# Cross-attention: the maxima of a row go round three PSUM banks, the score products round two

## The edit

The banks of the maxima go from two (4, 5) to three (4, 5, 2), counted through from row to row: 16 heads leave a remainder of 1 by three, and `par` is the row's number by three. TensorE waits for the maximum of three heads back, not two. In return the score products have two banks, 0 and 1, and a slot's mask product waits for the exponential two slots back, not three. The order on every engine stays.

```diff
         def max_bank(row, par, hd):
 
-            return (2, 6)[hd % 2] if is_row(row, 0) else 4 + hd % 2
+            return (2, 6)[hd % 2] if is_row(row, 0) else (4, 5, 2)[(HEADS * par + hd) % 3]
...
-                    if hd >= 2:
-                        pe.wait_ge(s2["smax"], HEADS * n + hd - 1)
-                    pe.matmul(bank[max_bank(n, hd)][0:T, 0:S2E], ...
+                    freed = 2 if is_row(n, 0) else 3
+                    if hd >= freed:
+                        pe.wait_ge(s2["smax"], HEADS * n + hd - freed + 1)
+                    pe.matmul(bank[max_bank(n, par, hd)][0:T, 0:S2E], ...
...
-                pe.wait_ge(s2["exp"], SLOTS * b + q + 1)
+                pe.wait_ge(s2["exp"], SLOTS * b + q + 2)
                 flags = flagk[:, par, q // HPB, :].unsqueeze(1).broadcast_to([KP, HPB, T])
-                pe.matmul(bank[q % 3][0:KP, 0:GT], negbig[:], flags, ...
+                pe.matmul(bank[q % 2][0:KP, 0:GT], negbig[:], flags, ...
```

More of the change, by code:

```diff
@@ L381, in heads_at, with max_bank @@
             return range(n, n + MAXIMA[q][place])
-        def max_bank(row, hd):
-            return (2, 6)[hd % 2] if is_row(row, 0) else 4 + hd % 2
+        def max_bank(row, par, hd):
+            return (2, 6)[hd % 2] if is_row(row, 0) else (4, 5, 2)[(HEADS * par + hd) % 3]
         def over_rows(mask):
@@ L1118, in row_max @@
                             pe.wait_ge(s["h1"], G + n - 2)
-                    if hd >= 2:
-                        pe.wait_ge(s2["smax"], HEADS * n + hd - 1)
-                    pe.matmul(bank[max_bank(n, hd)][0:T, 0:S2E], head(qst[par][0:ROWS], hd), pair(kst[par][0:ROWS], hd // 2), start=True, stop=True).then_inc(s2["max_ps"], 1)
+                    freed = 2 if is_row(n, 0) else 3
+                    if hd >= freed:
+                        pe.wait_ge(s2["smax"], HEADS * n + hd - freed + 1)
+                    pe.matmul(bank[max_bank(n, par, hd)][0:T, 0:S2E], head(qst[par][0:ROWS], hd), pair(kst[par][0:ROWS], hd // 2), start=True, stop=True).then_inc(s2["max_ps"], 1)
             def transpose_max(t, par):
@@ L1133, in mask_scores @@
                     pe.wait_ge(s2["flags"], b + 1)
-                pe.wait_ge(s2["exp"], SLOTS * b + q + 1)
+                pe.wait_ge(s2["exp"], SLOTS * b + q + 2)
                 flags = flagk[:, par, q // HPB, :].unsqueeze(1).broadcast_to([KP, HPB, T])
-                pe.matmul(bank[q % 3][0:KP, 0:GT], negbig[:], flags, start=True, stop=False, skip_group_check=True)
+                pe.matmul(bank[q % 2][0:KP, 0:GT], negbig[:], flags, start=True, stop=False, skip_group_check=True)
             def score(t, par, q, i):
                 n = HPB // 2 * (q % HPB) + i
-                mm = pe.matmul(bank[q % 3][0:KP, cols(i, 2 * T)], pair(kst[par], n)[:, cols(q // HPB, KP)], both(qst[par], n), start=False, stop=True, skip_group_check=True)
+                mm = pe.matmul(bank[q % 2][0:KP, cols(i, 2 * T)], pair(kst[par], n)[:, cols(q // HPB, KP)], both(qst[par], n), start=False, stop=True, skip_group_check=True)
                 if i == HPB // 2 - 1:
@@ L1642, in exponentials @@
                 act.wait_ge(s2["pv_done"], done + 1)
-                nc.scalar.activation(pr[q % PROBS][:].rearrange("k i q -> k (i q)"), bank[q % 3][0:KP, 0:GT], ACT.Exp, scale=1.0 / HD ** 0.5).then_inc(s2["exp"], 1)
+                nc.scalar.activation(pr[q % PROBS][:].rearrange("k i q -> k (i q)"), bank[q % 2][0:KP, 0:GT], ACT.Exp, scale=1.0 / HD ** 0.5).then_inc(s2["exp"], 1)
             def copy_pv(t, par):
@@ L2172, in maxima @@
                     wait_apart(dve, s2["max_ps"], HEADS * n + hd + 1)
-                    nc.vector.tensor_tensor_reduce(out=junk[:, hd % 2, :], in0=bank[max_bank(n, hd)][0:T, 0:S2], in1=biasq[:, par, :], scale=1.0, scalar=-3e38,
+                    nc.vector.tensor_tensor_reduce(out=junk[:, hd % 2, :], in0=bank[max_bank(n, par, hd)][0:T, 0:S2], in1=biasq[:, par, :], scale=1.0, scalar=-3e38,
                                                    op0=ALU.add, op1=ALU.max, accum_out=head(smax, hd).unsqueeze(1)).then_inc(s2["smax"], 1)
```

## What the kernel has to compute

```python
def _L0_xattn_ref(query, key, value, mask, wq, wk, wv, w_out):
    Q = split(jnp.einsum('bsd,ed->bse', query, wq))      # 32 x 16 x 112 x 16
    K = split(jnp.einsum('bsd,ed->bse', key, wk))        # 32 x 16 x 375 x 16
    V = split(jnp.einsum('bsd,ed->bse', value, wv))
    scores = jnp.einsum('bhqd,bhkd->bhqk', Q, K) / np.sqrt(hd)
    scores = jnp.where(mask[:, None, :, :] == 1, jnp.float32(-1000000000.0), scores)
    attn = jax.nn.softmax(scores, axis=-1)
    out = jnp.einsum('bhqk,bhkd->bhqd', attn, V)
    return jnp.einsum('bsd,ed->bse', out.transpose(0, 2, 1, 3).reshape(B, Sq, D), w_out)
```

## Where the time went without the edit

| | before |
|---|---|
| time, median of 3 runs | 1368.1 us (1367.13 to 1369.63) |
| span of the profiled execution | 1383.5 us |
| PE busy | 1274.6 us, 92% |
| DVE busy | 911.0 us, 66% |
| ACT busy | 647.8 us, 47% |
| maxima on DVE, L2173 | 512 pieces, 543 ns each |
| exponentials on ACT, L1643 | 384 pieces, 546 ns each |

### One profiled run, no edit

How to read it: one execution, slowest core, us unless ns; L and a number is a source line. 1 busy time by engine, 2 the same in 40 slices (tenths; PEclk the granted TensorE clock), 3 DMA queues, 4 the chain that set the end, 5 groups by cost and what they waited for, 6 DMA issues and landing times. The chain is left out here.

```text
span 1383.5 us, 34559 instructions
## 1 busy us (share of the span) xinstructions
PE 1274.6 (92%) x11122; PEld 1146.3 (83%) x11122; DVE 911.0 (66%) x2932; ACT 647.8 (47%) x1524; POOL 509.4 (37%) x709
## 2 busy tenths in 40 slices
PE   5899999999979889999999999999999987999994
PEld 4888988988978778888888888888888876888883
DVE  4685585674664567777776777777777666655548
ACT  3544334344333244555555555555555563555540
POOL 3242241242242332443344334433444361333335
PEclk9999999999999899999999999999999999999997
DMA  8599400000000254555555555455546243333359
GB/s 197 129 231 243 116 0 0 0 0 0 0 22 12 74 151 106 149 132 128 138 130 127 131 136 135 119 132 136 137 122 161 63 127 97 106 101 100 103 136 248
DMA packets 131263, 151.39 MB, mean 109 GB/s; under 512 B 41108, under 2 KB 111109, under 8 KB 131157
## 3 DMA queue, kind: packets, MB, share of 16 engines
q1 hardware_dynamic: 124436, 134.55, 40.0%
q0 software_dynamic: 6160, 15.69, 3.3%
q10 hardware_dynamic: 576, 0.07, 0.0%
HBM read 79.27 MB, written 45.82 MB: 90 GB/s over the span
## 5 line engine op out<-in xcount | busy, mean ns | idle before, releaser
L2173 DVE CUSTOM_DVE_ANT_0 junk<-psum,biasq 112x375 f32<-112x375 f32 x512 | 272.0, 543 | 131.5 <-issue 109.7
L1643 ACT ACTIVATE pr<-psum 125x448 f32<-125x448 f32 x384 | 206.0, 546 | 79.3 <-PE psum L1141 73.5
L1141 PE MATMUL psum<-qst,kst 97*125 97x224 f32 x768 | 223.2, 351 | 0.0
L1121 PE MATMUL psum<-kst,qst 96*112 96x376 f32 x512 | 185.8, 375 | 15.1 <-DVE smax L2173 14.6
L1141 PEld LDWEIGHTS psum<-qst,kst 97*125 97x125 f32 x768 | 145.3, 189 | 6.7
L1136 PE MATMUL psum<-flagk,negbig 125*125 125x448 bf16 x384 | 138.1, 360 | 0.0
L715 POOL TENSOR_TENSOR rs<-rs,neg_half 112x1 f32<-112x1 f32 x32 | 18.2, 570 | 302.4 <-DVE rs L2086 302.4
L1121 PEld LDWEIGHTS psum<-kst,qst 96*112 96x112 f32 x512 | 88.6, 177 | 44.1 <-DVE smax L2173 40.0
L839 POOL DMA_INDIRECT routed_y<-yb,yrow x61 | 58.6, 961 | 122.8 <-ACT yb L1820 115.2
L1155 PE MATMUL psum<-pr,vaug 125*32 125x112 f32 x3072 | 94.5, 263 | 0.0
L1155 PEld LDWEIGHTS psum<-pr,vaug 125*32 125x32 f32 x3072 | 70.8, 110 | 15.6 <-issue 11.1
(11 more groups left out here) (319 smaller groups left out, 3525.7 us busy)
## 6 DMA issues: line engine op xcount, KB each, us to landing
kst<-khi SPq DMA_DIRECT2D x64, 376.0 KB, 4.4
routed_h<-in_route_pad SPq DMA_DIRECT2D x6, 3640.0 KB
kst<-klo SPq DMA_DIRECT2D x32, 376.0 KB, 6.1
ctxT<-in_ctxT SPq DMA_DIRECT2D x32, 375.0 KB
hblk<-routed_h SPq DMA_DIRECT2D x61, 130.0 KB
qst<-qhi SPq DMA_DIRECT2D x128, 56.0 KB, 2.2
stage<-in_e SPq DMA_DIRECT2D x21, 256.0 KB, 3.8
maskq<-in_mask SPq DMA_DIRECT2D x32, 164.1 KB
```

The costliest lines, as they stand in the source:

```text
L1121: pe.matmul(bank[max_bank(n, hd)][0:T, 0:S2E], head(qst[par][0:ROWS], hd), pair(kst[par][0:ROWS], hd // 2), start=True, stop=True).then_in ...
L1141: mm = pe.matmul(bank[q % 3][0:KP, cols(i, 2 * T)], pair(kst[par], n)[:, cols(q // HPB, KP)], both(qst[par], n), start=False, stop=True, s ...
L1643: nc.scalar.activation(pr[q % PROBS][:].rearrange("k i q -> k (i q)"), bank[q % 3][0:KP, 0:GT], ACT.Exp, scale=1.0 / HD ** 0.5).then_inc(s ...
L2173: nc.vector.tensor_tensor_reduce(out=junk[:, hd % 2, :], in0=bank[max_bank(n, hd)][0:T, 0:S2], in1=biasq[:, par, :], scale=1.0, scalar=-3e ...
```

## A guess before measuring

The prediction took TensorE to bound the cross-attention, waiting almost only for VectorE's maxima. A gain of 20 us less a price of 8 us made 12 us, 0.9%: 1356 us, range 1343 to 1368.

## On the chip

About level: a run takes 0.49% less time than it did.

| | before | after |
|---|---|---|
| median of 20 runs | 1370.1 us | 1362.5 us |
| ratio, 95% interval | | 0.9951 (0.9943 to 0.9958) |
| span of the profiled execution | 1383.5 us | 1363.0 us |

The kernel is 0.49% faster, about 7 us, where 12 us were forecast. The two profiled spans differ by 20.5 us, and one of them misleads: none of the 20 timed runs of the kernel before lasts longer than 1372.6 us, so its profiled execution, at 1383.5 us, was an unusual one. A second trace of it was therefore taken (first experiment).

The account below looks back on a forecast made before the run.

Parts of the forecast that it names:

- TensorE sets the pace of the cross-attention: Cross-attention: TensorE busy 196 of 200 us, VectorE 146, ScalarE 110, at full granted clock; a row takes about 20 us.
- A third bank gives 0.7 us a row, 20 us in all: TensorE's waits for VectorE's maxima: a release one maximum sooner removes most, 0.7 us a row, 20 us in all.
- 24.2 us of waits in 20 rows: Cross-attention, 400 us: TensorE's weight loads for the maxima sat idle 83 times, 24.2 us in all.
- The price is 8 us, two waits of 0.1 to 0.2 us in every row: Score products, slots 11 and 1: mask products wait for the exponential two slots back, giving back 0.25 us a row.
- its second wait: Slot 1's mask product, load at 695.42, would wait 0.1 to 0.2 us for the exponential of slot 11.
- The rival, a loss at 1375 us: Cross-attention: maxima stalls mostly hidden, four row-end slots at ScalarE's pace lose 0.15 us each; slower by over 0.2%: 0.12.

Follow-up runs that it names:

- first experiment: The kernel before, with no edit, run again for a second trace: 1371.6 us, span of the profiled execution 1369.5 us.

## Review

### Why the direction was right and the size wrong

**The main cause.** The changed kernel is some 7 us faster (1362.5 beside 1370.1 us; 7.6 by the medians, 6.7 by the ratio), as the difference of two effects that were measured apart. With the score products alone on two banks the kernel took 1376.8 us, 6.8 above the 1370.0 us of the kernel before beside it. With the third bank of the maxima on top, which is the changed kernel, it took 1362.5 us: the shorter wait for the maxima is worth 14 us by the medians, 13 by the ratios (1.0047 less 0.9951 of 1370). With the three banks in place but the shorter wait given to one maximum of sixteen, it took 1377.5 us, so it is the wait that pays.

**TensorE sets the pace of the cross-attention.** Right: at full granted clock, two waits of some 0.16 us that were taken from it came off a row (18.96 to 18.63 us). Its busy time is no measure of that. The 196 of 200 us that the forecast read came from the unusual execution; a second trace of the same kernel has 200 of 200, the changed kernel 199.

**A third bank gives 0.7 us a row, 20 us in all.** This step failed; it was 14 us, so that 14 less 7 came out where 20 less 8 was forecast. The reading "24.2 us of waits in 20 rows" came from an execution that isn't typical: its span of 1383.5 us stood above every timed run (1369.6 us at most in the table shown then), which could have been seen beforehand. In a second trace of the same kernel the same window had 14.1 us. In the first trace 0.64 us a row was one long wait at the seventh maximum, which the second trace doesn't have, and that wait wasn't part of the kernel's usual time: with the shorter wait for all maxima but the seventh, the kernel took 1363.2 us, all of the gain. What a usual row had was three recorded waits of 0.16 us, 0.49 us in all, and 0.33 us of it came off. The third of them stands after a batch of value products, where the changed kernel shows the same 0.17 us idle ahead of the maximum with "issue" as its cause: that idle time stayed, so most of it wasn't VectorE's doing. By the traces of the kernel with the score products alone on two banks and of the changed kernel, the 26 steady rows gained 8.3 us, 0.32 us each where 0.7 were forecast; the remaining 6 us came off the first four rows and the last, which the forecast had priced like the others.

**The price is 8 us, two waits of 0.1 to 0.2 us in every row.** The size was near (6.8 us), the mechanism wrong, so that its closeness is luck. The forecast rightly saw that slot 11's mask product would now come just as the exponential two slots back ends, but the wait itself is 0.03 us and costs a usual row nothing; at slot 1, where it had put its second wait, none was recorded. It costs where something stands behind it in TensorE's queue: at the end of every third row the loop's branch. In the kernel before the branch ran at 730.4 us, 0.3 us ahead of slot 10's products and hidden under the value products; with two banks it ran 0.5 us behind the start of slot 10's products, and that row took 19.35 instead of 18.96 us. Seven such rows made 2.7 us. Another 3.0 us stood in a single event at the start: ScalarE comes late there, TensorE could work ahead by two slots and not three, stood 1.5 us, and then ran at the lower clock level, 0.55 to 0.59 granted for 8 us. With three banks for the score products in row 0 the time went from 6.4 us above the kernel before to 2.5 above (by the ratios), and with TensorE's loop written out as well to 1.2 below, within the noise of equal. So both places carry the price. Two things are left open: the loop written out was not measured on the kernel before, where it may bring something by itself, and the trace with both of these edits again has the lower clock level (0.50 granted from 504 to 508 us) and a step from row 0 to row 1 of 22.2 us, with a wait of 0.55 us there, so that three banks didn't always give back the whole of the start. In the changed kernel both places still cost: every third row takes 19.06 beside 18.63 us, with 0.30 to 0.37 us idle ahead of the first maximum behind the branch, and row 0 to 1 takes 22.3 us, where the kernel before has 21.0:

```profile
728.34 0.27 PEld L1122 LDWEIGHTS psum<-kst,qst 96*112 96x112 f32 x2 [0.35 <-issue]
```

The Trainium skill, "Advanced Engine Details and Errata", section "Control Flow Timing", has a compare-and-branch at about 108 ns. In this kernel the one on TensorE took 208 to 215 ns (medians of eight; single ones 76 to 227), and the measured figure is the one to reckon with here.

The Trainium skill, "TensorE: Matmul & The Clock Gate", section "Loop structure matters more than you think", says that a long wait for a transfer between matmuls makes the engine go cold. The stop here was short and for ScalarE. The trace agrees in direction: around the 1.5 us stop, in a stretch that was already broken up, the mask product took 0.57 us and not 0.35. That the stop alone brought the level down isn't shown: with the three banks in row 0 and the loop written out the level was down too, behind a wait of 0.55 us.

**The rival, a loss at 1375 us.** It supposed that the recorded stalls on the maxima were mostly hidden and the slots at a row's end went at ScalarE's pace. Its first half is what happened to a third of the recorded waiting (0.49 us recorded, 0.33 gained). Its second half didn't happen: with the score products alone on two banks two rows of three kept their 18.96 us.

### What to carry to other kernels

Compare the span of the profiled execution with the timed runs before taking a sum from its rows; where it stands outside them, the rows of waits may hold something that the kernel usually doesn't pay. When a ring of buffers gets shorter, price it at the places where the producer used to run ahead, a loop's branch and a consumer's late start, and not only by the wait of the steady slot. A bank moved from a ring with slack to one that stalls brought 14 us here, and half of that went back, nearly all of it at these two places. The changed kernel with both of them mended was not measured.

### What the runs showed that wasn't expected

- A wait that held TensorE's array up by 0.03 us, ahead of a loop's branch in its queue, cost 0.38 us, as the branch (0.21 us) and the register work behind it (some 0.45 us from the branch's end to the first maximum) lost their cover.
- With a stop of 1.5 us in a stretch with other gaps, the granted clock was 0.55 to 0.59 for about 8 us, where the same stretch without it had 1.00; stop and clock together cost 3.0 us. In another trace the level was as low (0.50 from 504 to 508 us) behind a wait of 0.55 us, so the stop isn't the only thing that sets it.
- The first profiled execution of the kernel before was 0.5 to 0.8 us a row slower than a second one, with the extra time ahead of the same maximum in each row. Its cause stays open.
